# Cross-attention block on one core: who loads keys and queries, when the values come, and which engine adds the output bias

## The chip, the core and the metric

The kernel runs on one core of a Trainium2 chip. A core has four engines that compute: TensorE (PE), VectorE (DVE), ScalarE (ACT) and GpSimd (POOL). A fifth, SyncE (SP), only issues transfers; ACT and POOL can issue them too. The engines run their own instruction lists and wait for each other by semaphores. The metric is the device time of one execution in microseconds, and the median of several executions is compared.

## The reference

The whole function is two transformer layers on x, 4 batches of 512 rows of 128 numbers, with a context of 154 rows of 96 numbers for each batch. The change touches only the first of four blocks:

```
xn = layernorm(x)                       # rows of 128
q = xn @ Wq + bq;  k = ctx @ Wk + bk;  v = ctx @ Wv + bv      # 16 heads of 8
p = softmax(clip(q k^T / sqrt(8), -1e4, 1e4))                 # 512 x 154 for each head
x = x + (p @ v) @ Wo + bo
```

If any value of p is not a number, all of them become 1/154, for which the kernel keeps the means of the values. After this block come a feed-forward with four-bit quantisation, a second attention with ternary weights and a mixture of experts. Their code is not changed.

## The kernel before, in words

The program is a row of stages, each a function with a `nc.Block()`: all engines meet at the end of each. The two that matter are `project` (L163 to L443) and `attend` (L525 to L1176).

`project` loads x, the context and the weights over SP's queue. It turns the context, projects the keys (L283), and VectorE splits them into three bf16 pieces, `kp` (L354 to L360), whose products later stand for an fp32 product. The pieces go to DRAM (L238) and come back as 12 transfers into `ks` (L245), 6 combinations of pieces by 2 heads of a pair. Rows 96 to 101 of `ks` are constants, ones for one head of a pair and zero for the other; VectorE adds them from `hp_rows` after GpSimd has cleared `ks` (L368). x is treated in four batches: statistics (L127 to L135), a power on GpSimd (L119), normalisation `xn` (L140), four transpositions on PE (L298), a copy by ScalarE (L337), the projection (L290), two activations (L331, L332) and again three pieces `qp` (L376, L378, L381; the last on GpSimd, L266, for batches 1 to 3). SP stores each batch's pieces (L249) and loads batch 0's back in six transfers (L450). VectorE does batch 0's pieces ahead of batch 1's normalisation, and the pieces of batches 1 to 3 after all normalisations. Then come the values: PE (L306, L307), VectorE's bias and masks (L403, L408), PE's means (L313), VectorE's absolute sums of the second attention's weights (L416), the keys' remainders `ks_rem` (L426) and scales. GpSimd ends its part with the output bias on all of x (L270). SP's last instruction is a wait for all four stores.

`attend` first finds, for batch 0, the largest product of each row and pair of heads: 32 units u, each one matmul (L770) into one of four banks. ScalarE moves two of three units to SBUF (L955), VectorE reduces the third itself (L1039) and folds the moved ones in halves (L1053), beginning beside u = 20, 23, 26 and 29. `keep_busy` (L76) gives PE matmuls without use, 12 after the peaks. VectorE then splits the negated maxima, PE turns them, and batch 0's scores start. GpSimd compares and rounds the second attention's weights in this time (L681 to L692). The first peaks of batch 0 stand alone; those of later batches lie among the scores of the batch before.

In the order lists below a row is an instruction of one engine: line, operation, output<-inputs and shape.

## Time and profile before

| | us |
|---|---|
| median of three runs | 590.4 (587.2 to 591.28) |
| the profiled execution's own time | 587.03 |
| its span | 585.7 |
| `project`, first instruction to VectorE's last (L442) | 0 to 51.10 |
| first peak matmul (L770) | 51.93 |
| four copies into `ctxT_rem` (L390) | 0.57 |
| store of the key pieces, 462 KB (L238), issue to landing | 6.7 |
| load of `sel`, 640 KB (L236), issue to landing | 5.9 |
| PE's means and total (L313 to L317), 45.46 to 49.1 | 3.6 |
| VectorE's reads of units 17 and 20 start at | 56.62 and 57.38 |

The busy shares of the span are PE 75%, DVE 68%, ACT 43% and POOL 30%. They are means over stages with different limits, so they say little on a change in the first 65 us. For this change the timeline of that stretch is read: for each engine what ran when, and in brackets how long the engine had been idle and for whom it waited. PEclk is TensorE's granted clock as a share of 2.4 GHz. DMA share is the mean busy share of the 16 DMA engines; it can be over 1 where packets overlap on one engine.

### The profile page before, as it was taken

To read this page: it belongs to the slowest core of one execution; us is meant where nothing else is said; L and a number is where in the kernel's file an instruction comes from. 1 tells how busy PE (TensorE), PEld (TensorE's weight loads), DVE (VectorE), ACT (ScalarE), POOL (GpSimd) and SP (SyncE) were. 2 spreads that over 40 slices of the span, in tenths; PEclk is the share of its full clock that TensorE was granted. 3 is DMA by queue.
4 is the path that set the end of the run, shared out by engine and by line. 5 is a ranking of instruction groups with operands and counts; after the bars stand their busy time and mean duration, and the time that the engine had idled before them with its cause. 6 is when DMAs were issued, how large, how long until landed. Compare 5 with 4: busy or idle time off the path is not lost. (4 is left out here: it accounts for less than half of the span.)

```text
span 585.7 us, 9050 instructions
## 1 busy us (share of the span) xinstructions
PE 440.5 (75%) x2593; PEld 293.0 (50%) x2606; DVE 399.5 (68%) x963; ACT 250.7 (43%) x565; POOL 175.0 (30%) x215
## 2 busy tenths in 40 slices
PE   3347787878878766988635795458997999999990
PEld 1124222332324333656614552146556999999960
DVE  5877668586787958998775575985883445554445
ACT  1234365656655613422244652753222555554520
POOL 4353581102023330222400000021007677665320
PEclk9996789999999977999557998667999999999996
DMA  6577900000001000000000000008901111111033
GB/s 200 100 109 147 141 3 2 3 2 3 0 2 12 2 0 0 2 0 2 0 0 1 1 2 1 0 1 247 326 3 50 40 49 44 45 39 33 22 101 117
DMA packets 34744, 27.11 MB, mean 46 GB/s; under 512 B 11212, under 2 KB 30231, under 8 KB 34709
## 3 DMA queue, kind: packets, MB, share of 16 engines
q1 hardware_dynamic: 31957, 21.98, 16.4%
q0 software_dynamic: 2752, 4.73, 3.0%
q8 instruction: 15, 0.25, 0.2%
q14 instruction: 20, 0.16, 0.1%
HBM read 20.25 MB, written 6.70 MB: 46 GB/s over the span
## 5 line engine op out<-in xcount | busy, mean ns | idle before, releaser
L2332 DVE TENSOR_TENSOR experts_hT<-experts_sg,experts_ps_u 128x512 f32<-128x512 f32 x39 | 26.8, 687 | 56.3 <-ACT experts_sg L2164 56.3
L2093 PE MATMUL experts_ps_g<-experts_xT,experts_c 128*128 128x128 f32 x312 | 60.5, 276 | 2.9 <-DVE experts_c L2325 1.6
L2094 PE MATMUL experts_ps_u<-experts_xT,experts_c 128*128 128x128 f32 x312 | 60.3, 275 | 0.0
L1989 POOL DMA_INDIRECT experts_x_in<-normal_tokens,experts_x_at x39 | 38.1, 978 | 51.3 <-DVE experts_x_at L2319 39.7
L978 ACT ACTIVATE attend_probs<-attend_ps_s 128x512 f32<-128x512 f32 x80 | 46.1, 595 | 12.5 <-PE attend_ps_s L791 8.0
L1994 POOL DMA_INDIRECT outputs_by_rank<-experts_y_sb,experts_y_at x39 | 39.2, 1005 | 36.0 <-ACT experts_y_sb L2169 21.2
L2093 PEld LDWEIGHTS experts_ps_g<-experts_xT,experts_c 128*128 128x128 f32 x312 | 47.3, 192 | 3.4 <-issue 1.8
L2094 PEld LDWEIGHTS experts_ps_u<-experts_xT,experts_c 128*128 128x128 f32 x312 | 47.4, 192 | 0.0
L955 ACT ACTIVATE attend_moved<-attend_ps_p 128x308 bf16<-128x308 f32 x71 | 29.4, 427 | 37.1 <-PE attend_ps_p L770 36.5
L2104 PE MATMUL experts_ps_y<-experts_c,experts_hT 128*128 128x128 f32 x312 | 43.2, 281 | 0.0
L770 PE MATMUL attend_ps_p<-att_ks,att_qs 96*128 (+1 forms) x112 | 34.3, 325 | 8.4 <-DVE attend_top L1039 4.9
L2104 PEld LDWEIGHTS experts_ps_y<-experts_c,experts_hT 128*128 128x128 f32 x312 | 37.8, 191 | 0.5 <-issue 0.5
L1106 DVE SCALAR_TENSOR_TENSOR attend_probs<-attend_probs,attend_ps_l 128x512 f32<-128x512 f32 x40 | 27.3, 683 | 10.8 <-PE attend_ps_l L809 8.2
L2160 ACT ACTIVATE experts_xT<-experts_ps_x 128x128 f32<-128x128 f32 x39 | 10.8, 276 | 51.5 <-PE experts_ps_x L2085 51.5
L1039 DVE TENSOR_REDUCE attend_top<-attend_ps_p 128x2 f32<-128x308 f32 x41 | 19.2, 475 | 18.9 <-PE attend_ps_p L770 18.9
L770 PEld LDWEIGHTS attend_ps_p<-att_ks,att_qs 96*128 (+1 forms) x112 | 11.1, 99 | 35.2 <-issue 21.8
L1254 PE MATMUL fp_feed_forward_ps_g<-ff_guT,fp_feed_forward_xqT 128*128 128x352 f32 x64 | 23.8, 521 | 5.0 <-DVE fp_feed_forward_h L1356 2.9
L791 PE MATMUL attend_ps_s<-att_qs,att_ks 102*128 102x512 bf16 (+3 forms) x64 | 24.7, 386 | 3.4 <-ACT attend_nT L948 2.6
L2158 ACT ACTIVATE experts_c<-experts_w 128x512 f32 x39 | 24.9, 639 | 2.8 <-DVE experts_hS L2220 1.7
L2164 ACT ACTIVATE experts_sg<-experts_ps_g 128x512 f32<-128x512 f32 x39 | 23.1, 592 | 5.7 <-PE experts_ps_u L2094 5.7
L480 POOL TENSOR_TENSOR fp_feed_forward_hq<-fp_feed_forward_h,fp_feed_forward_h_scale 128x704 f32<-128x704 f32 x8 | 12.7, 1602 | 33.7 <-DVE fp_feed_forward_h L522 33.7
L2152 ACT ACTIVATE experts_sg<-experts_ps_g 128x512 f32<-128x512 f32 x16 | 9.5, 597 | 27.9 <-PE experts_ps_u L2071 27.9
(421 smaller groups left out, 1067.4 us busy)
## 6 DMA issues: line engine op xcount, KB each, us to landing
experts_w<-in_L_ffn_w_e SPq DMA_DIRECT2D x2, 2048.0 KB, 12.3
att_qs<-q_pieces SPq DMA_DIRECT2D x24, 128.0 KB, 6.5
experts_w<-in_L_ffn_w_e SPq DMA_DIRECT2D x8, 256.0 KB, 6.8
experts_back<-outputs_by_rank SPq DMA_DIRECT2D x8, 256.0 KB, 4.9
q_pieces<-project_qp SPq DMA_DIRECT2D x4, 384.0 KB, 6.0
all_x_res<-in_x SPq DMA_DIRECT2D x4, 256.0 KB, 3.7
normal_tokens<-experts_xn SPq DMA_DIRECT2D x4, 256.0 KB, 4.1
out<-all_x_res SPq DMA_DIRECT2D x4, 256.0 KB, 2.4
```

The source lines that it names most:

```text
L770: nc.tensor.matmul(bank[:, 0:2 * KV], qs[0:ROWS, pr, bass.ds(b * S + t * P, P)], ks[0:ROWS, bass.ds(b, 1), pr, :, :].rearrange("p o h k -> ...
L791: last = nc.tensor.matmul(ps_s[:, c % 2, :], one(ks[k, bass.ds(b, 1), 2 * g + j // 2, j % 2, 0:KA]), qs[k, 2 * g + j // 2, bass.ds(b * S, ...
L955: nc.scalar.activation(moved[:, turn_of(u)].rearrange("p h k -> p (h k)"), bank[:, 0:2 * KV], ACT.Copy).then_inc(peaks_moved, 1)
L978: nc.scalar.activation(probs[:, c % W, :], ps_s[:, c % 2, :], ACT.Exp).then_inc(probs_ready, 1)
L1106: nc.vector.scalar_tensor_tensor(probs[:, c % W, :], probs[:, c % W, :], 1.0, floor_bank(c, following), ALU.min, ALU.max).then_inc(probs_c ...
L1989: nc.gpsimd.indirect_dma_start(x_in[:, r, :], None, x_d, bass.IndirectOffsetOnAxis(ap=x_at[:, s:s + 1], axis=0)).then_inc(tile_in[r], 16)
L1994: nc.gpsimd.indirect_dma_start(y_d, bass.IndirectOffsetOnAxis(ap=y_at[:, s:s + 1], axis=0), y_sb[:, r, :], None, bounds_check=TOP * T - 1, ...
L2093: nc.tensor.matmul(ps_g[:, r % 2, c * P:(c + 1) * P], c1[:, k, c * P:(c + 1) * P], xT[:, k, :], start=True, stop=True)
L2094: last = nc.tensor.matmul(ps_u[:, r % 2, c * P:(c + 1) * P], c3[:, k, c * P:(c + 1) * P], xT[:, k, :], start=True, stop=True)
L2104: last = nc.tensor.matmul(ps_y[:, r % 2, 0:D], hT[:, k, c * P:(c + 1) * P], c2[:, k, c * D:(c + 1) * D], start=(c == 0), stop=(c == FT - 1))
L2158: nc.scalar.activation(c1[:, r % R, :], w1[:, e, :].rearrange("p o f -> p (o f)"), ACT.Copy).then_inc(c1_ready, 1)
L2332: nc.vector.tensor_tensor(hT[:, r % R, :], sg[:, r % R, :], ps_u[:, r % 2, :], ALU.mult).then_inc(h_ready, 1)
```

## The change

- The six constant rows of `ks` come by a transfer from DRAM on SP's queue, ahead of the store of the key pieces. VectorE's two additions and the wait `zeroed` are gone; GpSimd clears rows 0 to 95 only.
- ScalarE issues the store of batch 0's query pieces, 4 of the 12 key loads and 3 of the 6 query loads of batch 0. SP issues 8 and 3, and then the other three stores.
- The values are worked out amid the batches: `ctxT_rem` first, PE's matmuls after the first query, VectorE's part after batch 2's normalisation, the means after the second query. The weight sums come ahead of the pieces of batches 2 and 3. The means are copied in two instructions instead of four.
- GpSimd's bias addition is gone. VectorE adds the bias in `attend`, in four parts after it has read units 5, 8, 11 and 14.
- Eight matmuls of `keep_busy` stand ahead of PE's wait for batch 0's queries.

PE in `project`, before (what follows the first projection of the queries):

```order
L298 MATMUL project_ps_x<-all_ident,project_xn 128x128 x8
L290 MATMUL project_ps_x<-project_xnT,project_wq 128x512
L298 MATMUL project_ps_x<-all_ident,project_xn 128x128 x4
L290 MATMUL project_ps_x<-project_xnT,project_wq 128x512 x2
L306 MATMUL project_ps_v<-project_wv,all_ctxT 128x128
```

and the same place now, from the last matmul of the means on, into `attend`:

```order
L310 MATMUL project_ps_c<-att_vr,project_per_kv 128x144
L295 MATMUL project_ps_x<-all_ident,project_xn 128x128 x4
L288 MATMUL project_ps_x<-project_xnT,project_wq 128x512
L295 MATMUL project_ps_x<-all_ident,project_xn 128x128 x4
L288 MATMUL project_ps_x<-project_xnT,project_wq 128x512
L325 MATMUL project_ps_v<-project_total,all_ones 128x1
L327 MATMUL project_ps_v<-ff_wsum,all_ones 128x7
L218 UNCONDITIONAL_BRANCH
L779 UNCONDITIONAL_BRANCH
L79 MATMUL attend_ps_o<-all_ident_b 128x512 x8
L793 MATMUL attend_ps_p<-att_ks,att_qs 128x308 x2
```

The values and means stood behind all queries; now they stand ahead of batches 2 and 3, and eight fillers come before the first peaks.

ScalarE in `project` now, from batch 0's activations on (`q_pieces` and `k_pieces` are the pieces in DRAM):

```order
L340 ACTIVATE project_qT,project_sums<-project_ps_x,project_bqs 128x512
L351 DMA q_pieces<-project_qp 128x3x512
L215 DMA att_ks<-k_pieces 8x32x154 x4
L346 ACTIVATE project_xnT<-project_ps_x 128x512
L339 ACTIVATE project_qp<-project_ps_x,project_bqs 128x512
L340 ACTIVATE project_qT,project_sums<-project_ps_x,project_bqs 128x512
L472 DMA att_qs<-q_pieces 16x8x512 x3
L346 ACTIVATE project_xnT<-project_ps_x 128x512
```

ScalarE had only activations; now batch 1's copy stands behind a store and four loads, and batch 2's behind three more.

VectorE in `attend` now, at the first peaks:

```order
L1063 TENSOR_REDUCE attend_top<-attend_ps_s 128x2
L1063 TENSOR_REDUCE attend_top<-attend_ps_p 128x2
L1172 TENSOR_TENSOR all_x_res<-all_x_res,att_bo 128x512
L1063 TENSOR_REDUCE attend_top<-attend_ps_p 128x2
L1172 TENSOR_TENSOR all_x_res<-all_x_res,att_bo 128x512
L1063 TENSOR_REDUCE attend_top<-attend_ps_s 128x2
```

Each of four reads is followed by a quarter of the bias addition, where nothing stood.

The diff, cut to its core (tables of constants and declarations are left out in part):

```diff
@@ -206,6 +204,16 @@
     wsum_ready, wsum_psum = sem("wsum_ready"), sem("wsum_psum")
+    qp_first = sem("qp_first")
+    FIRST_BY_ACT = 4
+    k_src = k_d.rearrange("i (r h d) (b k) -> i h d b r k", r=PR, h=2, b=B)
+    def load_keys(eng, c):
+        for hp in range(2):
+            row = (2 * c + hp) * DH
+            eng.dma_start(ks[row:row + DH, :, :, hp, :].rearrange("p b r k -> p (b r) k"),
+                          k_src[COMBOS[c][1], hp].rearrange("d b r k -> d b r k")).then_inc(k_in, 16)
@@ -218,9 +226,9 @@
                              (bq[:], a["L0_xattn_bq"].rearrange("(d o) -> d o", o=1)),
-                             (hp_rows[:], a["c_hp_rows"]), (rem_mask[:], a["c_rem_mask"]), (wv[:], a["L0_xattn_Wv"]),
+                             (rem_mask[:], a["c_rem_mask"]), (wv[:], a["L0_xattn_Wv"]),
                              (bv[:], a["L0_xattn_bv"].rearrange("(o d) -> o d", o=1).broadcast_to([P, D])),
-                             (bo[:], a["L0_xattn_bo"].rearrange("(o d) -> o d", o=1).broadcast_to([P, D]))):
+                             (keep["bo"][:], a["L0_xattn_bo"].rearrange("(o d) -> o d", o=1).broadcast_to([P, D]))):
                 sp.dma_start(dst, src).then_inc(w_in, 16)
@@ -234,27 +242,22 @@
             sp.dma_start(sel[:].rearrange("p n k -> p (n k)").bitcast(U16), a["c_sel"]).then_inc(sel_in, 16)
+            sp.dma_start(ks[ROWS:MROWS].rearrange("p b r h k -> p (b r h k)").bitcast(U16), a["c_hp_rows"]).then_inc(k_in, 16)
             sp.wait_ge(kp_ready, 1)
             sp.wait_ge(kp_out, 16)
-            sp.wait_ge(zeroed, 1)
-            k_src = k_d.rearrange("i (r h d) (b k) -> i h d b r k", r=PR, h=2, b=B)
-            for c, (_, ki) in enumerate(COMBOS):
-                for hp in range(2):
-                    row = (2 * c + hp) * DH
-                    sp.dma_start(ks[row:row + DH, :, :, hp, :].rearrange("p b r k -> p (b r) k"),
-                                 k_src[ki, hp].rearrange("d b r k -> d b r k")).then_inc(k_in, 16)
-            for b in range(B):
+            sp.wait_ge(filled, 1)
+            for c in range(FIRST_BY_ACT):
+                load_keys(sp, c)
+            load_queries(sp, keep, 0, qp_first, range(NC // 2))
+            for b in range(1, B):
                 sp.wait_ge(qp_ready, b + 1)
                 sp.dma_start(q_d[b].rearrange("i p t -> p i t"), qp[:, b]).then_inc(qp_out, 16)
-                if b == 0:
-                    sp.wait_ge(qp_out, 16)
-                    load_queries(sp, keep, b)
-            sp.wait_ge(qp_out, 16 * B)
+            sp.wait_ge(qp_out, 16 * (B - 1))
         def _(pool):
-            for buf, value in ((ks[:].rearrange("p b r h k -> p (b r h k)").bitcast(I32), 0), (ones[:], 1.0), (per_kv[:], 1.0 / KV), (ctxT_rem[:], 0.0)):
+            for buf, value in ((ks[0:ROWS].rearrange("p b r h k -> p (b r h k)").bitcast(I32), 0), (ones[:], 1.0), (per_kv[:], 1.0 / KV), (ctxT_rem[:], 0.0)):
                 nc.gpsimd.memset(buf, value).then_inc(filled, 1)
@@ -264,11 +267,6 @@
                 nc.gpsimd.tensor_tensor(qp[:, b, 2, :], qT[:, b, :], qp[:, b, 1, :], ALU.subtract).then_inc(qp_ready, 1)
-            pool.wait_ge(xn_ready, B)
-            pool.wait_ge(w_in, 16 * N_W)
-            nc.gpsimd.tensor_tensor(x_res[:], x_res[:], bo[:].unsqueeze(1).broadcast_to([P, TILES, D]), ALU.add).then_inc(boxed, 1)
-            pool.wait_ge(boxed, 1)
@@ -289,30 +287,40 @@
-            pe.wait_ge(w_in, 16 * N_W)
-            for b in range(B):
+            def turn(b):
                 pe.wait_ge(xn_ready, b + 1)
                 last.then_inc(xT_psum, 1)
-                if b != 1:
-                    query(max(b - 1, 0))
-            query(B - 1)
-            pe.wait_ge(cT_ready, 2)
...
-            last.then_inc(mean_psum, 1)
+            def values():
+                pe.wait_ge(cT_ready, 2)
...
+                last.then_inc(v_psum, 1)
+            def means():
+                pe.wait_ge(k_ready, 2)
+                pe.wait_ge(v_ready, 1)
...
+                last.then_inc(mean_psum, 1)
+            pe.wait_ge(w_in, 16 * N_W)
+            turn(0)
+            query(0)
+            values()
+            turn(1)
+            query(1)
+            means()
+            for b in range(2, B):
+                turn(b)
+                query(b)
             pe.wait_ge(total_ready, 1)
@@ -332,12 +340,25 @@
             act.wait_ge(bqs_ready, 1)
-            for b in range(B):
+            def turned(b):
                 act.wait_ge(xT_psum, b + 1)
                 nc.scalar.activation(xnT[:, b, :], ps_x[:, b % 2, :], ACT.Copy).then_inc(xnT_ready, 1)
-                if b != 1:
-                    query(max(b - 1, 0))
-            query(B - 1)
+            turned(0)
+            query(0)
+            act.wait_ge(qp_ready, 1)
+            act.dma_start(q_d[0].rearrange("i p t -> p i t"), qp[:, 0]).then_inc(qp_first, 16)
+            act.wait_ge(kp_out, 16)
+            act.wait_ge(filled, 1)
+            for c in range(FIRST_BY_ACT, NC):
+                load_keys(act, c)
+            turned(1)
+            query(1)
+            load_queries(act, keep, 0, qp_first, range(NC // 2, NC))
+            for b in range(2, B):
+                turned(b)
+                query(b)
@@ -362,14 +383,6 @@
-            v.wait_ge(filled, 4)
-            for hp in range(2):
-                dst = ks[ROWS:MROWS, :, :, hp, :]
-                ins = nc.vector.tensor_scalar(dst, dst, hp_rows[ROWS:MROWS, hp:hp + 1], None, ALU.add)
-                if hp == 0:
-                    step(ins)
-            ins.then_inc(zeroed, 1)
             def query(b):
@@ -380,22 +393,22 @@
-            for b in range(1, B):
+            def rows(b):
                 v.wait_ge(x_in[b], 16)
                 statistics(v, ch, x_res, b)
-                query(b - 1) if b == 1 else None
-                normal(v, b, xn, x_res).then_inc(xn_ready, 1)
             rest = ctxT[:].rearrange("p (b k) -> p b k", b=B)[:, :, KA:KV]
+            v.wait_ge(filled, 4)
             for j in range(G):
             ins.then_inc(cT_ready, 1)
-            for b in range(1, B):
-                query(b)
-            step(nc.vector.tensor_reduce(total[:], sums[:], AX.X, ALU.add))
-            settle()
-            v.sem_inc(total_ready, 1)
+            rows(1)
+            normal(v, 1, xn, x_res).then_inc(xn_ready, 1)
+            query(0)
+            rows(2)
+            normal(v, 2, xn, x_res).then_inc(xn_ready, 1)
             v.wait_ge(filled, N_FILL)
@@ -408,7 +421,9 @@
             v.sem_inc(v_ready, 1)
+            rows(3)
+            normal(v, 3, xn, x_res).then_inc(xn_ready, 1)
+            query(1)
             v.wait_ge(bw_in, 16 * N_BW)
@@ -416,7 +431,12 @@
             v.sem_inc(wsum_ready, 1)
-            v.wait_ge(k_in, 16 * 2 * NC)
+            query(2)
+            query(3)
+            step(nc.vector.tensor_reduce(total[:], sums[:], AX.X, ALU.add))
+            settle()
+            v.sem_inc(total_ready, 1)
+            v.wait_ge(k_in, 16 * (2 * NC + 1))
             for hp in range(2):
@@ -425,10 +445,9 @@
             v.wait_ge(mean_psum, 1)
-            for b in range(B):
-                mean = ps_c[:, b // 2, (b % 2) * H * VW:(b % 2 + 1) * H * VW].rearrange("p (h d) -> p h d", h=H)
-                step(nc.vector.tensor_copy(v_mean[:, b, :].rearrange("p (h d) -> p h d", h=H), mean[:, :, 0:DH]))
+            for n in range(2):
+                mean = ps_c[:, n, 0:2 * H * VW].rearrange("p (b h d) -> p (b h) d", b=2, h=H)
+                step(nc.vector.tensor_copy(v_mean[:, 2 * n:2 * n + 2, :].rearrange("p b (h d) -> p (b h) d", h=H), mean[:, :, 0:DH]))
             v.wait_ge(wsum_psum, 1)
@@ -443,11 +462,14 @@
-def load_queries(sp, keep, b):
+def load_queries(eng, keep, b, stored=None, combos=range(NC)):
     src = keep["q_d"][b].rearrange("i (r e) t -> i e r t", r=PR)
-    for c, (qi, _) in enumerate(COMBOS):
-        sp.dma_start(keep["qs"][2 * c * DH:2 * (c + 1) * DH, :, b * S:(b + 1) * S], src[qi]).then_inc(keep["q_in"][b], 16)
+    if stored is not None:
+        eng.wait_ge(stored, 16)
+    for c in combos:
+        qi = COMBOS[c][0]
+        eng.dma_start(keep["qs"][2 * c * DH:2 * (c + 1) * DH, :, b * S:(b + 1) * S], src[qi]).then_inc(keep["q_in"][b], 16)
@@ -594,6 +616,7 @@
     SUMS, OUT_TURN, OUT = 2,5,8
+    BIAS_AT = (5, 8, 11, 14)
     first_banks = [ps_p[:, 0, :], ps_p[:, 1, :], ps_s[:, 0, :], ps_s[:, 1, :]]
@@ -900,6 +923,7 @@
+            keep_busy(nc, ident_b, ps_o[:, 0, :], 8)
             pe.wait_ge(q_in[0], 16 * NC)
@@ -1143,6 +1167,9 @@
                     peak(0, u, first_banks[u % len(first_banks)])
+                if u in BIAS_AT:
+                    at = slice(BIAS_AT.index(u) * NT, BIAS_AT.index(u) * NT + NT)
+                    step(nc.vector.tensor_tensor(x_res[:, at, :], x_res[:, at, :], bo[:].unsqueeze(1).broadcast_to([P, NT, D]), ALU.add))
                 if u in (20, 23, 26, 29):
@@ -2437,7 +2465,7 @@
     rem_mask = np.zeros((P, G), np.float32)
-    hp_rows = np.zeros((MROWS, 2), np.float32)
+    hp_rows = np.zeros((MROWS - ROWS, B, PR, 2, KV), np.uint16)
     for h in range(H):
@@ -2447,7 +2475,7 @@
     for hp in range(2):
-        hp_rows[ROWS + 3 * hp:ROWS + 3 * hp + 3, hp] = 1.0
+        hp_rows[3 * hp:3 * hp + 3, :, :, hp, :] = one
     steps = np.zeros((P, STEPS), np.float32)
```

## Rows read from the trace of the kernel before

**Rows 1.** Timeline, projection: start, us, engine line op, count, [idle before <-releaser]

```profile
12.43 1.11 DVE L140 TENSOR_SCALAR project_xn<-all_x_res,project_mv,project_rstd 128x128 f32<-128x128 f32 x4
...
13.63 2.92 DVE L368 TENSOR_SCALAR att_ks<-att_ks,project_hp_rows 6x4928 bf16<-6x4928 bf16 x2
...
14.88 0.60 ACT L337 ACTIVATE project_xnT<-project_ps_x 128x512 f32<-128x512 f32 x1 [5.06 <-PE project_ps_x L298]
...
17.64 0.69 ACT L331 ACTIVATE project_qp<-project_ps_x,project_bqs 128x512 bf16<-128x512 f32 x1 [2.17 <-PE project_ps_x L290]
...
18.15 1.02 POOL L119 TENSOR_TENSOR project_rstd<-project_veps,project_mhalf 128x4 f32<-128x4 f32 x1 [9.44 <-DVE project_veps L135]
...
19.03 0.69 DVE L376 TENSOR_TENSOR project_qT<-project_qT,project_qp 128x512 f32<-128x512 f32 x1 [0.95 <-ACT project_qT L332]
...
19.13 0.57 POOL L261 MEMSET project_v_raw<- 128x576 f32 x1
...
19.75 2.49 DVE L378 CAST project_qp<-project_qT 128x512 bf16<-128x512 f32 x1
...
19.85 12.16 SPq L245 DMA_DIRECT2D att_ks<-k_pieces  x12
...
20.16 1.80 POOL L261 MEMSET att_ks_rem<- 102x2048 int32 x1
```

**Rows 2.** Waits of SP's queue, 0 to 52: us, times, longest

```profile
SPq L210 <- DMA q_pieces<-project_qp: 5.9, 1, 5.9
...
SPq L245 <- DMA k_pieces<-project_kp: 3.2, 1, 3.2
...
SPq L210 <- PEq L210: 3.0, 1, 3.0
```

**Rows 3.** Timeline, end of the projection

```profile
37.05 1.44 DVE L376 TENSOR_TENSOR project_qT<-project_qT,project_qp 128x512 f32<-128x512 f32 x1 [0.34 <-ACT project_qT L332]
...
38.02 2.73 SPq L450 DMA_DIRECT2D att_qs<-q_pieces  x6
...
40.15 4.50 POOL L270 TENSOR_TENSOR all_x_res<-all_x_res,project_bo 128x2048 f32<-128x2048 f32 x1
...
40.56 4.78 DVE L408 TENSOR_SCALAR att_vr<-project_v_raw,project_rem_mask 128x144 f32<-128x144 f32 x4
...
50.94 0.16 DVE L442 TENSOR_TENSOR att_is_nan<-project_total 128x1 f32<-128x1 f32 x1
...
51.93 0.42 PE L770 MATMUL attend_ps_p<-att_ks,att_qs 96*128 96x308 bf16 x2 [2.22 <-PEq L210]
```

**Rows 4.** Timeline, first peaks of the attention

```profile
55.42 7.85 POOL L681 TENSOR_SCALAR ff_neg_w<-ff_w,ff_mhalf_w 128x96 f32<-128x96 f32 x7
...
57.38 0.48 DVE L1039 TENSOR_REDUCE attend_top<-attend_ps_p 128x2 f32<-128x308 f32 x1 [0.29 <-PE attend_ps_p L770]
...
59.34 1.18 DVE L1053 TENSOR_TENSOR attend_folded<-attend_folded 128x960 bf16<-128x960 bf16 x1
...
61.45 5.01 PE L79 MATMUL attend_ps_o<-all_ident_b 128*128 128x512 bf16 x12
```

**Rows 5.** Windows, PE: stretch, us, busy (x), PEclk, DMA share, GB/s

```profile
24.00:32.00 8.00, 4.62 (x13) 1.00 0.67 60
...
44.00:46.00 2.00, 0.54 (x2) 0.50 1.09 273
...
76.00:78.00 2.00, 1.88 (x6) 0.56 0.00 0
```

**Rows 6.** Lines L245 and L249: ns min/median/max, first and last start; landing in us

```profile
L245 SPq DMA_DIRECT2D att_ks<-k_pieces x12: 655/742/1854, 19.8 to 30.2; - x12
...
DMA to landing us min/median/max: 5.7/6.0/6.6
```

**Rows 7.** Lines L1053 (at 110 to 150 us) and L688

```profile
L1053 DVE TENSOR_TENSOR attend_folded<-attend_folded x4: 325/441/651, 121.4 to 130.8; 128x960 bf16<-128x960 bf16 x1, 128x480 bf16<-128x480 bf16 x1, 128x640 bf16<-128x640 bf16 x1, 128x320 bf16<-128x320 bf16 x1
...
L688 POOL TENSOR_SCALAR ff_w<-ff_w,ff_half_w x7: 533/590/2831, 72.3 to 78.0; 128x128 f32<-128x128 f32 x4, 128x96 f32<-128x96 f32 x1, 128x1024 f32<-128x1024 f32 x1, 128x512 f32<-128x512 f32 x1
```

More of the change, by code:

```diff
@@ L299, in _ @@
                 last.then_inc(xT_psum, 1)
-                if b != 1:
-                    query(max(b - 1, 0))
-            query(B - 1)
-            pe.wait_ge(cT_ready, 2)
-            for b in range(B):
-                nc.tensor.matmul(ps_v[:, 0, b * D:(b + 1) * D], ctxT[:, b * KV:b * KV + KA], wv[:], start=True, stop=True)
-                last = nc.tensor.matmul(ps_v[:, 1, b * D:(b + 1) * D], ctxT_rem[:, b, :], wv[:], start=True, stop=True)
-            last.then_inc(v_psum, 1)
-            pe.wait_ge(v_ready, 1)
-            pe.wait_ge(filled, N_FILL)
-            for b in range(B):
-                for k, (w, val) in enumerate(((per_kv, va), (per_kv, vr))):
-                    last = nc.tensor.matmul(ps_c[:, b // 2, (b % 2) * H * VW:(b % 2 + 1) * H * VW], w[:], val[:, b].rearrange("p h d -> p (h d)"),
-                                            start=(k == 0), stop=(k == 1))
-            last.then_inc(mean_psum, 1)
+            def values():
+                pe.wait_ge(cT_ready, 2)
+                for b in range(B):
+                    nc.tensor.matmul(ps_v[:, 0, b * D:(b + 1) * D], ctxT[:, b * KV:b * KV + KA], wv[:], start=True, stop=True)
+                    last = nc.tensor.matmul(ps_v[:, 1, b * D:(b + 1) * D], ctxT_rem[:, b, :], wv[:], start=True, stop=True)
+                last.then_inc(v_psum, 1)
+            def means():
+                pe.wait_ge(k_ready, 2)
+                pe.wait_ge(v_ready, 1)
+                for b in range(B):
+                    for k, (w, val) in enumerate(((per_kv, va), (per_kv, vr))):
+                        last = nc.tensor.matmul(ps_c[:, b // 2, (b % 2) * H * VW:(b % 2 + 1) * H * VW], w[:], val[:, b].rearrange("p h d -> p (h d)"),
+                                                start=(k == 0), stop=(k == 1))
+                last.then_inc(mean_psum, 1)
[9 more added lines that the diff above has]
+                query(b)
             pe.wait_ge(total_ready, 1)
@@ L2458, in constants @@
     tri = np.triu(np.ones((P, P), np.float32), 1)
[L2459 removed]
+    return {"c_steps": steps, "c_tri": tri, "c_ident": np.eye(P, dtype=np.float32), "c_sel": sel.reshape(P, -1), "c_rem_mask": rem_mask, "c_hp_rows": hp_rows.reshape(MROWS - ROWS, -1)}
 def kernel(**inputs):
```

10 lines of the change are left out of this document (3 added, 7 removed).

## The prediction

> **What bounds the kernel now.** The page's chain of waits covers the end of the program only, so I read the stretch that changes, 0 to 80 us, in order of time: each engine's timeline first, then the waits of SP, then the granted clock by windows. Everything from the projection to the experts is a row of stages, and `nc.Block()` lets an engine into the next stage only when all have left the last. So a stage is worth what its last engine does, and the question is who is last.
>
> In the first 20 us [rows 1] VectorE splits the keys, writes the constant rows (2.92 us), makes statistics, and then needs 2.49 us for a cast of 512 columns that takes 0.43 us elsewhere: GpSimd's three fills run beside it until 21.96. SP waits for the constant rows only until 16.6 and then 3.2 us longer for the store of the key pieces [rows 2], so the rows delay no transfer. At 19.85 SP begins its 12 key loads; issuing them takes 12.16 us, and only then does it store the queries of batch 0. At the end of the stage [rows 3] four multiplications on VectorE (L408) take 4.78 us: they began 0.4 us after GpSimd's 4.50 us bias addition and ended 0.7 after it, so they were held by it for some 4.1. VectorE goes on to 51.10; SP's last store lands at about 48.4, after which SP waits 3.0 us for the others [rows 2]. The first peak matmul starts at 51.93. **VectorE is last, with the DMA 2.7 us behind**: this is the most that work taken from VectorE can bring unless the last store moves too.
>
> In the attention stage [rows 4] the first peaks follow each other in 0.77 us for three units, and VectorE idles 0.29 of them; from 57.38, when the folds start, it has a step behind every peak. PE then has 12 filler matmuls (5.01 us, 0.42 each). The clock [rows 5] is at the lower of its levels, 1.2 GHz, at 44 to 46, after PE had done nothing since 38; the filler's 0.42 shows the lower one too (512 columns), and it is low again at 76 to 78.
>
> **Part by part.** *Constant rows.* VectorE loses 2.92 us before the second batch's statistics. The DMA that takes their place stands before the store of the key pieces on SP's queue. It moves 118 KB onto six partitions; the nearest is the load of `sel`, 640 KB in 5.9 us from issue to landing (table ahead). By its share 1.1 us, by a bound of nothing below (it may run beside `sel`). I take 1.0: the key loads start at 20.9 instead of 19.85.
>
> *VectorE and ScalarE up to the last store.* I walk the new order with durations of [rows 1, 3, 6]. VectorE is free at 13.6; four copies 0.57 (table); statistics 1.5 (from the end of L368 to GpSimd's power, 1.6); the power 1.02: at 16.9 the second batch can be normalised. GpSimd then begins its fills (0.57, 0.57, 1.80), which did hold the cast; no row shows a normalisation beside a fill. Either it ends at 18.0, or the fills hold it to 19.7 and it ends at 20.8. I take the second, since cast and normalisation are both one-input operations from SBUF to SBUF. Query 0's pieces (0.69, 0.43, 0.69) are then ready at 22.7, against 22.97 now: **the 2.92 us are given back to the fills**. ScalarE stores them (0.6) and issues four key loads. No row has ScalarE issuing; SP's rows go from 0.66 to 1.85, mean 1.01. With the mean it is free at 27.4. Behind these issues its own work is queued: turning batch 1 (0.60), PE's projection (2.1), two activations (1.35), done at 31.5; three query loads at 0.46, to 32.9. PE has done the means by then (3.6 now, at the lower clock, so some 2 from 30.1 on; VectorE had the values at 28.5, after 1.5 + 1.1 + 1.1 + 1.4 + 0.7) and turned batch 2 by 33.2. Each of batches 2 and 3 then costs 0.60 + 2.1 + 1.35 with a hand-over: 37.4 and 41.5. VectorE 1.12 and GpSimd 1.15 make 43.85, and the last store, which now starts alone, lands 6.0 later [rows 6]: 49.9.
>
> *VectorE at the end of the stage.* GpSimd's 4.50 us are gone and so are 4.1 of L408; the values and weight sums lie between the batches. After query 3 (42.7) it has total, `ks_rem`, means and scales, some 3.5 us as now: 46.2. VectorE is no longer last; **the store of batch 3 is late next**. With 0.83 from the last engine to PE [rows 3], PE enters at 50.7 against 51.93: gain 1.2 us.
>
> *Eight filler matmuls* stand ahead of the wait for batch 0's queries. Those land before the stage ends (SP cannot leave earlier), so nothing is waited for there and the filler is all on the path. PE has had nothing since about 43, and after such a pause the clock was low: 8 x 0.42 = 3.3 us; at the upper level half of it, 1.7. I take 3.3. What it can give is a clock at the upper level for the peaks, worth 0.77 against ScalarE's two moves of 0.38 each: nothing while ScalarE and VectorE set the pace.
>
> *Bias on VectorE.* Four additions of 128x512 at 0.69 (L376 at 19.03) fall into the idle 0.29 of four groups. Each group becomes 0.43 + 0.69 = 1.12 (a peak's row, [rows 4], less its overlap, and an addition) instead of 0.77, so 4 x 0.35 = 1.4 us, and the folds wait behind. GpSimd's comparisons (7.85 us, L681) run then. The nearest rows of a two-input operation beside GpSimd are 1.44 for 0.69 (L376 at 37.05) and 1.18 for 0.65 (the second fold, [rows 4, 7]): nothing to 0.75 each. I take 0.55 for two, 1.1, less the fold's own 0.5 and 0.1, as the folds now come when the comparisons are done: together 1.4 + 0.5 = 1.9, rounded down to 1.5 because the four banks let PE run ahead by part of a group.
>
> The Trainium skill, page "SBUF — State Buffer", section "Who interferes with whom", says that a VectorE instruction with two SBUF inputs and a GpSimd one that reads SBUF exclude each other for the whole instruction. By that rule the fold at 59.34 would have waited for the comparison of 1024 columns; by [rows 4] it took 1.18, so the trace does not show the full hold. L376 does agree with it.
>
> **Sum**: -1.2 + 3.3 + 1.5 = **+3.6 us** on the profiled execution's 587.0, so 590.6. That execution is 3.4 below the median 590.4, so by the median 594.0.
>
> The rest of the program gets the same instructions. Bank and clock phases of the first attention batch (now low at 76 to 78) may shift: -1.5 to +1.5, taken as nothing.
>
> **Rivals.** *A, the forecast* (0.45): each overlap at its nearest row. *B, all overlaps go well* (0.25): the fills don't hold the normalisation (-1.8), ScalarE's issues cost 0.7 (-1.2), the filler meets the upper clock (-1.6): 3.6 - 4.6 = -1.0, so 589.4, or 588 with a better clock in the first batch. For it: all three are rows that occur. Against: the pause of PE before the filler, about 7 us. To be faster by over 1% it would need 5 us more, and nothing here has them: 0.06, and 0.01 for the unforeseen.
>
> *C, ScalarE is held by its own key loads* (0.15), the case on the other side. SP's issues grew to 1.85 us when the load share stood at 0.67 from 24 to 32 [rows 5]: issuing is paced by draining. If ScalarE's four drain evenly with SP's eight, it is free only when all are nearly done, at about 33 instead of 27.4. All later batches move by 5.6: +9.2, so 599.6. It decides from 29.7 on. Against: the first issues, into an empty queue, took 0.7 to 0.8.
>
> The Trainium skill's page "DMA: Bandwidth & Descriptors", section "Issuing engines are not separate DMA queues", says that transfers issued by several engines share the same 16 engines and only the issuing time is saved. This is C's side, and it also means that the keys land hardly earlier.
>
> *D, the additions are held by GpSimd* (0.12), the full-hold rule as a mechanism here: one addition waits out the comparison of 1024 columns (2.8 us, [rows 7]) in place of the 0.5 taken, +2.3 or more: +5.9, so 596.3. For it: L408. Against: the fold's row. *The two queues do nothing* for the key loads: that may well be, and costs nothing, for their landing (before 38, when the query loads start) is not last in A. The remaining 0.03 is unforeseen.
>
> **Numbers.** About 1% (5.9 us) is what a measurement of this kernel can tell from no change. Likeliest 594.0. Range 587 to 599.5: down to B and a little below for the spread of the runs, up to C. Faster by over 1%: 0.07; within 1%: 0.72; slower by over 1%: 0.21 (C, half of D).
>
> **What would show it.** In the changed trace: `xn` of batch 1 beside GpSimd's fills, 1.1 us or 3.9; ScalarE's gap between its second and third copy (27.4 or 33); SP waiting for `q_pieces` at the stage's end and VectorE done 3 us earlier; the first peak about 2 us later than 51.93, with eight L79 matmuls at 0.42 before it; additions at 0.69 or far longer. I am wrong if the stage ends well before 48 (then ScalarE's chain was overpriced), or if the first peak starts before 51.

## The result, and the profile after

The changed kernel takes 586.55 us (median of 20 runs, 582.81 to 589.55) against 587.72 for the kernel before in the same session (20 runs, 585.72 to 592.14). The ratio is 0.9952, with a 95% interval from 0.9932 to 0.9973: 2.8 us faster, where 3.6 us slower was forecast; the two medians alone differ by 1.2 us. A repeat of it, in a later session, gave 0.9961 [0.9928, 0.9995].

The profiled execution of the changed kernel took 582.81, the fastest of its 20 (span 581.3); that of the kernel before took 587.03 (span 585.7). Its 4.2 us flatter the change. The repeat's profiled execution took 586.53, near its median, and is used beside it below.

The columns are those of [rows 1]. First VectorE and ScalarE of the changed kernel in the projection:

```profile
16.64 3.40 DVE L140 TENSOR_SCALAR project_xn<-all_x_res,project_mv,project_rstd 128x128 f32<-128x128 f32 x4 [1.13 <-POOL project_rstd L119]
...
21.14 0.69 DVE L394 TENSOR_TENSOR project_qp<-project_qT,project_qp 128x512 bf16<-128x512 f32 x1
...
21.86 0.41 ACTq L351 DMA_DIRECT2D q_pieces<-project_qp  x1
22.37 3.54 ACTq L215 DMA_DIRECT2D att_ks<-k_pieces  x4
25.95 0.60 ACT L346 ACTIVATE project_xnT<-project_ps_x 128x512 f32<-128x512 f32 x1 [6.94 <-issue]
...
28.72 0.88 ACTq L472 DMA_DIRECT2D att_qs<-q_pieces  x2
29.30 0.68 ACT L340 ACTIVATE project_qT<-project_ps_x,project_bqs 128x512 f32<-128x512 f32 x1
```

GpSimd's fills hold the normalisation (3.40 us against 1.11 in [rows 1]) as forecast, and the pieces of query 0 are ready at 21.83. ScalarE is free of its issues at 25.91 (22.37 + 3.54), and its query loads are issued while its activation runs. Then TensorE, from the third batch's projection to the peaks:

```profile
26.61 2.07 PE L288 MATMUL project_ps_x<-project_xnT,project_wq 128*128 128x512 f32 x2 [4.86 <-ACT project_xnT L346]
...
33.31 1.12 PE L288 MATMUL project_ps_x<-project_xnT,project_wq 128*128 128x512 f32 x2 [0.69 <-ACT project_xnT L346]
...
36.36 1.13 PE L288 MATMUL project_ps_x<-project_xnT,project_wq 128*128 128x512 f32 x2 [1.50 <-ACT project_xnT L346]
...
44.18 3.57 PE L79 MATMUL attend_ps_o<-all_ident_b 128*128 128x512 bf16 x8 [2.91 <-PEq L218]
47.55 0.72 PE L793 MATMUL attend_ps_p<-att_ks,att_qs 96*128 96x308 bf16 x2
```

TensorE enters the attention stage at 44.18, not at 51.93 [rows 3], and has its first peak at 47.55, behind the filler. The waits of SP's queue to 52, as in [rows 2], say why:

```profile
SPq L255 <- POOL project_qp L269: 10.2, 3, 4.1
SPq L215 <- DMA k_pieces<-project_kp: 6.8, 1, 6.8
SPq L218 <- DMA q_pieces<-project_qp: 2.0, 1, 2.0
...
SPq L218 <- PEq L218: 0.2, 1, 0.2
```

SP now comes to each store before its pieces are ready (10.2 us in three waits), and waits 2.0 us for the last store to land where it waited 5.9 [rows 2]; no engine is later than that store by more than 0.2. In windows (columns as in [rows 5], all engines before the clock), the changed kernel:

```profile
36.00:40.00 4.00, 1.13 (x2) 0.30 (x2) 2.03 (x5) 1.67 (x4) 1.15 (x1) 0.82 0.67 175
40.00:44.00 4.00, 1.02 (x4) 0.93 (x4) 3.17 (x14) 0.00 (x0) 1.15 (x1) 0.50 0.53 186
```

and the kernel before:

```profile
36.00:40.00 4.00, 1.41 (x13) 1.22 (x11) 3.37 (x7) 1.02 (x3) 2.12 (x2) 1.00 0.36 94
40.00:44.00 4.00, 0.00 (x0) 0.00 (x0) 3.96 (x2) 0.00 (x0) 4.00 (x2) 0.76 1.15 134
44.00:48.00 4.00, 2.54 (x10) 2.54 (x11) 3.82 (x18) 0.00 (x0) 0.64 (x1) 0.50 1.01 301
```

Before, the DMA engines were at 0.36 from 36 to 40, since SP waited for the store of batch 0 before it could issue the query loads:

```profile
SPq L450 <- DMA q_pieces<-project_qp: 5.1, 1, 5.1
```

Then loads and three stores came at once and kept them full until 48. Now they are half empty (0.53) when the last store is issued at 41.3.

Three marks carry the rest: the first peak; the **turn** behind the first peaks (the first transpositions of the attention, 128x128 bf16); and **rsum**, the first RECIPROCAL of `attend_rsum`. What happens between turn and rsum is taken up in the last section.

| profiled execution | TensorE enters | first peak | turn | first peak to turn | rsum | turn to rsum | ratio |
|---|---|---|---|---|---|---|---|
| before | 51.93 | 51.93 | 68.25 | 16.3 | 98.0 | 29.8 | 1 |
| changed | 44.18 | 47.55 | 64.30 | 16.8 | 94.1 | 29.8 | 0.9952 |
| changed, repeat | 45.28 | 48.44 | 65.10 | 16.7 | 96.3 | 31.2 | 0.9961 |

### The profile page after: what moved, and what is told of

Its sections match the earlier page's. It is cut to its first block and busy times, and to the rows that moved or that the text cites. A ratio compares the mean times of both kernels' runs of the same rounds, so it can differ in the third digit from the quotient of the medians.

```text
span 581.3 us, 9065 instructions
## 1 busy us (share of the span) xinstructions
PE 445.0 (77%) x2601; PEld 296.4 (51%) x2614; DVE 394.7 (68%) x963; ACT 250.1 (43%) x565; POOL 170.5 (29%) x214
## 5 line engine op out<-in xcount | busy, mean ns | idle before, releaser
L2191 ACT ACTIVATE experts_sg<-experts_ps_g 128x512 f32<-128x512 f32 x39 | 23.1, 592 | 5.7 <-PE experts_ps_u L2121 5.7
```

## The experiments

All ratios are against runs of the kernel before on the same chip, with 95% intervals. A code cut shows only the lines that matter; `...` stands for what is left out.

**The repeat.**

> The changed kernel itself, unedited, so that it stands beside its variants on one chip. Expected: ratio to the kernel before 0.995, and the stage entered at 44.2 in the profiled execution. If the last store's landing (2.4 us in the first trace, where 6.0 was forecast) is an accident of that execution, TensorE enters 1 to 3 us later here.

Measured: 0.9961; TensorE enters at 45.28, after 3.5 us of waiting for the last store. From its issue to its landing the store took 3.8 us here and 2.4 in the first trace, both far below 6.0: the early landing is no accident, but its size differs by 1.4 us between two executions of one kernel.

**No filler.** `-            keep_busy(nc, ident_b, ps_o[:, 0, :], 8)`

> The changed kernel without the eight filler matmuls at the start of the attention stage; nothing else. Theory 1 (the filler lies wholly on the path, and its clock gives the peaks nothing, since VectorE and ScalarE pace them): the first peak starts 3.3 us earlier than with it (47.55 becomes about 44.3) and the turn after the first peaks (64.30) comes 3 us earlier, so the time is 3 us below the changed kernel: a ratio to the kernel before of about 0.990 against 0.995. Theory 2 (the filler pays for itself through the clock): the first peaks of PE stay at 1.2 GHz, the peaks become slower by about as much as the filler cost, and the turn comes at 64 as before: ratio 0.995. What tells them apart is the time from first peak to turn: 16.75 in theory 1, about 20 in theory 2.

Measured: 582.6 us, ratio 0.9887 [0.9842, 0.9932]. First peak 44.42, turn 61.74: 3.1 us earlier at the first, 2.6 at the second, for the stretch between is 17.3 and not 16.8. This is theory 1, with a refund of half a microsecond.

**The filler moved into the projection**, where TensorE waits anyway:

```
+            pe.wait_ge(xnT_ready, B)
+            keep_busy(nc, keep["ident_b"], ps_x[:, 0, :], 5)     # behind L327
-            keep_busy(nc, ident_b, ps_o[:, 0, :], 8)
```

> The changed kernel with the eight filler matmuls of the attention stage's start taken out and five put at the end of TensorE's work in the projection, where it waits for the last store anyway (41.3 to 44.2). Theory 1 (the filler's cost is its place on the path): the first peak starts 3.1 to 3.4 us earlier than with the eight, at 44.4, as without any filler, and if the five keep the clock up, the first peaks take no longer than with the eight: the turn after them at 61.0, ratio 0.989. Theory 2 (the eight at the start of the stage are needed for the clock): the peaks run at 1.2 GHz, the turn comes at 61.7 or later, and part of the lead is lost again behind it: ratio 0.992 or more.

Measured: 583.04 us, 0.9882 [0.9846, 0.9919]. The ratio is that without filler: the five cost nothing that can be told, and gave nothing. In the trace the first peak comes at 46.72 and not at 44.4, as the last store was waited for 4.0 us; the first peaks take 0.72 for two matmuls, the lower clock, and the stretch to the turn is 17.3, both as without filler. So theory 1 holds for the cost, but its turn at 61.0 did not come (64.03).

```profile
41.44 2.29 PE L79 MATMUL project_ps_x<-all_ident_b 128*128 128x512 bf16 x5
...
46.72 0.67 PE L795 MATMUL attend_ps_p<-att_ks,att_qs 96*128 96x308 bf16 x2 [2.99 <-PEq L218]
47.19 0.72 PE L795 MATMUL attend_ps_s<-att_ks,att_qs 96*128 96x308 bf16 x2
```

**The filler in the kernel before.** The same line added there.

> The kernel before with the eight filler matmuls at the start of the attention stage, and nothing else. Theory 1 (pure cost but for a faster clock in the first peaks): the first peak 3.1 us later, 55.0 instead of 51.93, and the stretch from it to the turn 15.3 instead of 16.31, as with the filler and GpSimd's addition in another run: the turn 2.1 us later, ratio 1.0035. Theory 2 (the filler gives nothing back): the stretch stays at 16.3, ratio 1.005 or more.

Measured: 1.0009 [0.998, 1.0038]. First peak 54.85 instead of 51.93, turn 70.34 instead of 68.25: 2.9 later, of which 0.8 comes back. Theory 1 by its trace; the interval of the ratio holds theory 1's 1.0035 and also no cost at all.

**One queue.** ScalarE issues nothing; SP issues twelve key loads, then the store of batch 0, then its six loads.

```
-    FIRST_BY_ACT = 4
+    FIRST_BY_ACT = NC
...
+            sp.wait_ge(qp_ready, 1)
+            sp.dma_start(q_d[0]..., qp[:, 0]).then_inc(qp_first, 16)
+            load_queries(sp, keep, 0, qp_first)
```

> The changed kernel with all key loads, the store of batch 0's queries and its six loads issued by SP alone; ScalarE issues nothing. Theory 1 (the early end of the projection comes from the early query batches; a second queue only takes work from SP and gives it to ScalarE): ScalarE is free of its 3.5 us of issuing, so batch 1's copy comes at about 22.4 instead of 25.95, and the batches run 1 to 3 us earlier; but SP issues twelve key loads in some 12 us (to 33), then store and six loads (4 us, to 39), so the stores of batches 1 to 3 follow at 39 to 41 and the last lands at about 44: end of the stage within 1 us of the changed kernel, ratio 0.995 +- 0.002. Theory 2 (two queues are what brought the gain): the key loads land later, ks_rem waits for them, SP's last store comes late with the queue behind it, and the stage ends 3 us or more later: ratio 1.000 or more.

Measured: 1.0075 [1.0043, 1.0107], 4.4 us slower than the kernel before. VectorE is done at 42.7, but SP's queue is that of the kernel before again:

```profile
SPq L218 <- DMA q_pieces<-project_qp: 6.0, 1, 6.0
SPq L467 <- DMA q_pieces<-project_qp: 4.7, 1, 4.7
```

TensorE enters at 48.92, and with the filler the turn comes at 69.31, 1.1 us later than in the kernel before, and rsum 2.4 later. The rest of the 4.4 us was not located.

Theory 2, but which part of it, queue or order?

**One queue, early store.** As the run before, with the store of batch 0 behind SP's first two key loads.

```
             for c in range(FIRST_BY_ACT):
                 load_keys(sp, c)
+                if c == 0:
+                    sp.wait_ge(qp_ready, 1)
+                    sp.dma_start(q_d[0]..., qp[:, 0]).then_inc(qp_first, 16)
```

> One queue again: ScalarE issues nothing, SP issues two key loads, then the store of batch 0's queries, then the other ten key loads, then all six query loads, then the stores of batches 1 to 3. Theory 1 (what the second queue gives is only that the store of batch 0 goes out ahead of the key loads, so that SP reaches the stores of batches 1 to 3 as soon as they are ready): SP has its key loads issued at about 33, the query loads at 36, the last store at 41 as in the changed kernel, and TensorE enters the stage at 44 to 45: ratio 0.995. Theory 2 (the keys drain faster from two queues, or a store behind key loads in the same queue lands late): the last store lands 5 us or more after its issue and TensorE enters at 47 or later: ratio 1.000 or more. ScalarE is free for batch 1 at 22.4 instead of 25.9 in either case, which by itself saves nothing, as VectorE's order holds batch 2 back.

Measured: 0.9964 [0.9936, 0.9992]; SP waits 2.0 us for the last store and TensorE enters at 44.37. The only difference from the run before is the place of that store, and the intervals of the two do not meet. **Theory 1: it is the position of the store and not the second queue.** The Trainium skill, page "DMA: Bandwidth & Descriptors", section "Issuing engines are not separate DMA queues", says that transfers of several issuers share the same 16 engines and only issuing time is saved; this run agrees: SP waits 2.0 us for the last store with one queue and with two.

**The query loads late.** SP issues all six, ScalarE's three among them, directly ahead of the last store.

```
             for b in range(1, B):
+                if b == B - 1:
+                    load_queries(sp, keep, 0, qp_first)
                 sp.wait_ge(qp_ready, b + 1)
```

> The changed kernel, but batch 0's six query loads are issued by SP directly ahead of the last store, after the stores of batches 1 and 2, instead of at 28 to 30 by SP and ScalarE. Theory 1 (the last store lands late when loads stand ahead of it): the loads go out at about 38 to 41, the store at 41 to 42, it lands 5 to 6 us later, and TensorE enters the attention stage at 47 to 48 instead of 44.2 to 45.3: ratio 1.000. Theory 2 (the landing of a store does not depend on the loads ahead; it is early because the keys are through): it lands 2 to 4 us after its issue and TensorE enters at 45 to 46: ratio 0.996.

Measured: 1.003 [1.0002, 1.0058], 4 us above the changed kernel. The store is issued at 42.23 and waited for 5.9 us; TensorE enters at 49.03.

```profile
39.26 2.93 SPq L472 DMA_DIRECT2D att_qs<-q_pieces  x6
42.23 0.43 SPq L256 DMA_DIRECT2D q_pieces<-project_qp  x1
...
SPq L218 <- DMA q_pieces<-project_qp: 5.9, 1, 5.9
```

The two stores before it, with no loads directly ahead, landed after 2.4 and 2.9 us, the last one after 6.3. So for the last store the 6.0 of [rows 6] was the loads ahead of it. The other traces agree: in the five kernels with six query loads directly ahead of the last stores SP waits 5.8 to 6.0 us for the last one, in the eleven traces where the query loads go out well before them 2.0 to 4.0. One trace lies between (5.2, the bias and the early store in the kernel before, below).

**The values late**, with VectorE's part of them.

```
             query(0)
-            values()
             turn(1)
             query(1)
-            means()
             for b in range(2, B):
                 turn(b)
                 query(b)
+            values()
+            means()
```

> The changed kernel with the value projections and the means, on TensorE and on VectorE, back behind the last query as in the kernel before. Theory 1 (placing them between the batches takes their work from the end of the stage, and keeps TensorE busy so that batches 2 and 3 are projected at 2.4 GHz, 1.12 us instead of 2.1): VectorE has some 4 us more after the last query, and the stage ends at about 47 instead of 44: ratio 1.000. Theory 2 (VectorE waits for the key loads at the end anyway, so it has room): under 1 us, ratio 0.996. The duration of the projections of batches 2 and 3 tells whether the values between the batches are what raised the clock: 2.1 if so, 1.1 if not.

Measured: 1.0 [0.9968, 1.0032]. VectorE ends at 47.0, after the last store has landed, and TensorE enters at 47.58: theory 1. The projections take 2.07 (batches 1 and 2) and 1.13: without the means between them, batch 2 meets the lower clock. Even so the last store goes out at 40.30, 1.0 us before that of the changed kernel, where TensorE turns batch 2 only behind the means. What the place of the values gains is VectorE's work at the end of the stage, not an earlier store.

**The fills early.**

```
-            on_pool(pool, range(0, 2))
             for buf, value in ((v_raw[:], 1.0), (va[:], 1.0), (ks_rem[:]...
-            on_pool(pool, range(2, B))
+            on_pool(pool, range(0, B))
```

> The changed kernel with GpSimd's three later fills moved ahead of its first two powers, into a stretch in which it idles. Theory 1 (the fills hold VectorE's normalisation of batch 1, 3.40 us against 1.11): the normalisation takes 1.1, the pieces of query 0 are ready 1.0 to 2.3 us earlier than 21.83. If the chain from there (ScalarE's store, key issues, batches 1 to 3) is what ends the stage, the stage ends 1 to 2 us earlier: ratio 0.992. Theory 2 (ScalarE's key issues wait for the landing of the key pieces, which does not move): ScalarE is free at the same 25.9, the stage's end stays at 44: ratio 0.995. Or the fills now hold the splitting of the keys ahead of the key store, then everything comes up to 3 us later: ratio 1.000.

Measured: 0.9972 [0.9936, 1.0008]. The normalisation takes 1.11 and query 0's pieces are ready at 21.05, but the last batch comes only 0.3 earlier, as the means hold TensorE until 31.7. Theory 2: no gain that can be told.

**The constant rows by VectorE**, as before, in the changed kernel; the key loads wait for them.

```
-            sp.dma_start(ks[ROWS:MROWS]..., a["c_hp_rows"]).then_inc(k_in, 16)
+            for hp in range(2):
+                dst = ks[ROWS:MROWS, :, :, hp, :]
+                ins = nc.vector.tensor_scalar(dst, dst, hp_rows[ROWS:MROWS, hp:hp + 1], None, ALU.add)
```

> The changed kernel with the constant rows written by VectorE in 2.92 us, as before, and not by DMA. Theory 1 (the forecast's: the rows' time is given back to GpSimd's fills, which hold the second batch's normalisation 2.3 us; with the rows first, the normalisation comes after the fills): query 0's pieces are ready at 22.5 to 23 instead of 21.83, the stage is entered within 1 us of the changed kernel: ratio 0.996. Theory 2 (the 2.92 us are on the path of all batches): the entry comes 2.9 us later, ratio 1.000.

Measured: 1.0019 [0.9992, 1.0046], 3.7 us above the changed kernel; TensorE enters at 49.14, 3.9 later than in the repeat. Theory 2, and more. GpSimd's power, the fills behind it and the pieces of query 0 (24.95) all come 3.1 us later than in the changed kernel, so the fills hide nothing; and ScalarE's four loads, which now go out when SP has issued all its eight, take longer to issue:

```profile
24.99 0.41 ACTq L351 DMA_DIRECT2D q_pieces<-project_qp  x1
25.50 6.15 ACTq L216 DMA_DIRECT2D att_ks<-k_pieces  x4
31.69 0.60 ACT L346 ACTIVATE project_xnT<-project_ps_x 128x512 f32<-128x512 f32 x1 [12.63 <-issue]
```

**The bias on GpSimd**, as before, in the changed kernel.

```
+            nc.gpsimd.tensor_tensor(x_res[:], x_res[:], keep["bo"][:]..., ALU.add).then_inc(boxed, 1)
-                if u in BIAS_AT:
-                    ...
```

> The changed kernel with the output bias added by GpSimd at the end of its projection work, as before, and not by VectorE among the first peaks. Theory 1 (GpSimd's 4.5 us addition is in the way again, and VectorE's additions fill its waits): GpSimd ends at 41.3 + 4.5 = 45.8 and the copies of ks_rem run beside it, so the stage is entered at 46.6 to 47 instead of 44.2 to 45.3, and the stretch from first peak to turn shrinks from 16.7 by 0.4 or less: ratio 0.998 to 1.000. Theory 2 (the four additions on VectorE cost their forecast 1.5 us): the stretch shrinks by 1.5 and the ratio is 0.996.

Measured: 0.9976 [0.9945, 1.0006]. TensorE enters at 47.68, 2.4 later than in the repeat, and from the first peak (50.82) to the turn (66.12) it is 15.3 instead of 16.7. Each theory had one half: GpSimd's addition holds VectorE's copies (four took 0.80 us in the kernel before), and the four additions on VectorE cost 1.4.

```profile
39.70 5.97 DVE L451 COPY att_ks_rem<-att_ks 102x416 bf16<-102x416 bf16 x4
...
40.68 4.51 POOL L273 TENSOR_TENSOR all_x_res<-all_x_res,att_bo 128x2048 f32<-128x2048 f32 x1
```

**The bias alone, in the kernel before**: the reverse of that edit, and nothing else of the change.

> The kernel before with one part of the change: the output bias on VectorE amid the first peaks. L408 takes 0.9 us instead of 4.78, so VectorE is done at about 47.0 instead of 51.1. Theory 1 (the last store then ends the stage, as it landed at 48.4): TensorE enters at 49.2 instead of 51.9, and the additions cost 0.4: 2.3 us, ratio 0.996. Theory 2 (the additions cost 1.5): ratio 0.998.

Measured: 1.0006 [0.9976, 1.0036]. TensorE enters at 48.24 (the last store landed at 47.5, still 6.0 after its issue), turn 65.48, 2.8 earlier than before, but rsum 97.0, only 1.0 earlier. At the lower clock the additions cost 0.9 (17.2 instead of 16.3). On the 1.8 us lost in between see the last section. Neither theory expected that nothing would be left.

**The bias and the early store, in the kernel before**: the edit of the early store on SP's loop over the key loads, its six query loads behind that loop.

> The run before this plus one more edit: SP stores batch 0's queries after its first two key loads instead of after all twelve. All else of the kernel before stays: one queue, constant rows by VectorE, values at the end, no filler at the stage's start. Theory 1 (the position of that store is what made the last store early): SP reaches the stores of batches 1 to 3 at about 37, the last goes out at 41 with no query loads ahead of it and lands at 43 to 44, VectorE is last at 47.0 and TensorE enters at 47.8, 4.1 us before the kernel before: with 0.4 for the additions ratio 0.994, as good as the whole change. Theory 2 (the last store also needs the second queue or the new order of the batches): TensorE enters at 49 as in the run before this: ratio 0.996 or more.

Measured: 0.9971 [0.9939, 1.0003]. TensorE enters at 48.48, with VectorE (47.6) last, no earlier than in the run before (48.24). The last store landed at about 46, so it did not set the stage's end. The ratio is lower than in the run before, but the two intervals overlap, and the turn is not earlier (65.81 against 65.48); the traces part only behind it. Theory 1's landing at 43 to 44 did not come either. The store went out at 40.3 as hoped, but was waited for 5.2 us: SP had stood idle 2.4 us for the pieces of query 0 (ready at 23.1), and the DMA engines were full (a share of 1.10 and over from 34 to 42). In this kernel the position alone showed no gain.

**One queue, early store, filler in the projection.**

> The edits of the two runs before it together: one queue with the early store, and the five filler matmuls inside the projection. If each does what theory 1 says, ratio 0.989; if the single queue costs what theory 2 says, 0.995 or more.

Measured: 583.43 us, 0.9895 [0.9856, 0.9935]. The same **without any filler**:

> The changed kernel without the eight filler matmuls and with SP issuing everything (batch 0's store after two key loads). Three kernels without those eight stood at 0.9882 to 0.9895, the changed one at 0.995 and 0.996. If the eight are a pure cost and the second queue gives nothing but the early store: ratio 0.988 to 0.990. If the five in the projection helped the two kernels that had them: 0.992.

Measured: 583.16 us, 0.9899 [0.9849, 0.9949]. Four kernels without the eight matmuls stand at 0.9882 to 0.9899, four with them that enter the stage at 44 to 45.5 (changed, repeat, one queue with early store, fills early) at 0.9952 to 0.9972. From first peak to turn the first four take 17.3 us, the others 16.7 to 17.0. **The change without its filler beats both kernels**: by 0.0109 in the mean, 6.4 us, the one before, and by some 4 us the changed one, of which the traces show 2.5 at the turn (61.74 against 64.30, and 62.20 against 64.74 with one queue); where the rest comes from is open. The four rest on 6 or 7 runs each.

## Why the prediction was wrong, point by point

*The fills hold the normalisation:* right (3.40 us). *The rows' 2.92 us are given back to the fills:* **wrong**. The fills stand behind GpSimd's power, which waits for the statistics, so they move with the rows. I had compared the pieces of query 0 with their old time (22.97) and not with what the new order gives with the rows still in it (24.95, in the run with the rows on VectorE). That run puts the rows' removal at 3.7 us, partly because it keeps ScalarE's issues at 3.54 us instead of 6.15.

*ScalarE free at 27.4, query loads 1.4 us more:* 25.91, and nothing. The query loads' issues, which stand behind the activations, run beside them (28.72 beside 28.71 to 29.98).

*2.1 us for each projection:* **wrong** for batches 2 and 3, which took 1.12. The 2.1 is the row of batch 0 at the lower clock, and I used it for all. The means between the batches keep TensorE at work from 26.6 to 32.6, the clock is at 2.4 GHz from 32 to 38, and the late-values run shows 2.07 again for batch 2. Batch 2 was turned at 32.6 and not 33.2, and two projections were 1.9 shorter: 2.5 us, so the last store goes out at 41.3 instead of 43.85.

*It lands 6.0 later:* **the largest miss of the first trace**: 2.4 us, 3.6 of the 6.2 by which the store landed before the forecast 49.9. In the repeat it took 3.8, 2.2 of 5.0, and the earlier issue counts for more. The row was read with what stood around it left out: six loads and two stores ahead of it. The late-loads run puts the loads back and has 5.9 of waiting. I had written that this store "now starts alone", and still took the old number.

*VectorE after query 3 needs 3.5 us:* right (3.4), from an earlier start: it was done at 43.4, not 46.2.

So TensorE enters at 44.2 to 45.3, not 50.7: the stage gave 6.6 to 7.8 us where 1.2 was forecast. These are the terms of the sum that failed: the landing of the last store, put at 6.0 and measured at 2.4 and 3.8, and the projections of batches 2 and 3, put at 2.1 and measured at 1.12 and 1.13.

*The filler costs 3.3:* right in size (3.4 and 3.2, and 3.1 by leaving it out). *It gives nothing back:* nearly; 0.3 to 0.8 between first peak and turn. *Bias 1.5:* right, 1.4 at the higher clock and 0.9 at the lower. One of the four additions took 1.22 beside GpSimd's comparisons, three 0.67 or 0.68.

By my own steps with these sizes, from the repeat: -6.6 + 3.2 (filler) + 0.3 (16.7 for 16.3, bias and refund together) = -3.1, the shift of its turn. The Trainium skill, page "SBUF — State Buffer", section "Who interferes with whom", says that a VectorE operation with two SBUF inputs contends with GpSimd's reads, and a copy in one of VectorE's two-port modes with GpSimd altogether, as the port pair they share is locked by one of the two. The addition beside the comparison of 1024 columns does not show such a lock: it began at 51.56 and took 1.22, with that comparison running from 50.72 to 53.96. The copies in the run with the bias on GpSimd do: 5.97 us for four, beside an addition of 4.51.

Rival C did not happen here; with the rows on VectorE ScalarE was free at 31.65, most of the way to its 33. Of B's parts only ScalarE's issues went part of the way (0.88 us each, between 1.01 and 0.7); the fills held and the filler met the lower clock. The result lies within the 1% that had a chance of 0.72, but that is luck: it came from none of the cases, as all of them kept the last store's landing at 6.0 us, though it was the term that set the stage's end, and the range's lower end of 587.0 was worked out with it. The row to bound it by was in the trace: a DMA share of 1.0 and over from 40 to 48, which said that the wait was for a backlog.

## What to carry to other kernels

In these kernels the landing time of one and the same 384 KB store went from 2.4 us to over 6 with what stood ahead of it, so it belongs to the backlog as much as to the transfer: before a row's landing is used for the new order, list what stands ahead of it there and here. A store on which later loads hang belongs in the queue as soon as its data is ready, even between other loads; a second issuing engine is one way to get it there, not the reason for the gain. Filler in front of a stage whose other engines set the pace was nearly a plain cost here. Price a step that is moved against the new order with and without it, not against its old time.

## What the runs showed of the hardware

From the turn to the first rsum the traces fall into two groups, whatever the kernel: 29.8 us in the kernel before, the changed one and four more, 31.0 to 31.7 in the eleven others, the repeat of the changed kernel among them. The windows of the repeat

```profile
80.00:95.00 15.00, 10.09 (x44) 3.74 (x48) 12.81 (x21) 6.69 (x15) 2.24 (x2) 0.89 0.01 2
```

and of the changed kernel's first trace

```profile
80.00:95.00 15.00, 10.81 (x54) 3.90 (x55) 13.71 (x31) 8.68 (x19) 1.78 (x4) 1.00 0.01 2
```

show a stretch of lower clock after 80 us in one and not in the other. After 80 us all eleven traces of the second group have one, with a granted clock of 0.50 and some 3 us long, and none of the six has. Nearer the turn, before 80 us, every trace has one at 0.50, so that one does not part the groups. The later stretch goes with a loss of 1.2 to 1.9 us, the most in two kernels where it lasts over 6 us (31.7 from turn to rsum). The run with the bias alone in the kernel before has it too, from 86 to 89, which fits with its 2.8 us at the turn and 1.0 at rsum. Two executions of the same kernel fell on both sides. What decides it was not tried, and that the stretch alone makes the loss is not shown.
